# Local attention: sums on VectorE, a PSUM bank for the norms, layernorm operations from PSUM, and a new order on four engines

**Profile.** One profiled execution on the slowest core, in us unless ns is written; L12 is line 12 of the kernel. 1 busy time (PEld: TensorE's weight loads), 2 busy tenths in 40 slices (PEclk: granted clock), 3 DMA queues, 4 the chain that ended last, 5 costly groups with the idle time before them and its releaser, 6 DMA issues.

```text
span 446.2 us, 18442 instructions; the slowest of 8 cores (439.5 to 446.2 us)
## 1 busy us (share of the span) xinstructions
PE 387.9 (87%) x7636; PEld 311.6 (70%) x7636; DVE 315.4 (71%) x851; ACT 309.2 (69%) x927; POOL 218.7 (49%) x241
## 2 busy tenths in 40 slices
PE   7869887799998989898989898989899887598786
PEld 6647566577776877777877787777777776465675
DVE  2679987567573776767676767676867685998396
ACT  2559842678885887878787878888888773465350
POOL 1063352677572839494848475755555100566010
PEclk9989999999996999999999999999999999999999
DMA  6992006000034000600051005100000000000000
GB/s 158 316 327 82 1 1 189 3 5 3 3 99 142 4 1 5 225 16 4 3 199 46 1 4 192 51 3 3 4 4 3 2 2 0 2 1 0 3 1 13
DMA packets 10479, 23.72 MB, mean 53 GB/s; under 512 B 1086, under 2 KB 8476, under 8 KB 9628
## 3 DMA queue, kind: packets, MB, share of 16 engines
q1 hardware_dynamic: 10396, 22.54, 16.0%
HBM read 22.40 MB, written 0.13 MB: 50 GB/s over the span
## 4 chain that ended last, share of the span: by engine, by line
PE 56%; DVE 20%; ACT 11%; issue 7%; SPq 2%; DMA 2%; POOL 1%; DVEq 0%; ACTq 0%; POOLq 0%
PE PS L461 10%; PE PS L481 5%; PE PS L551 5%; PE PS L493 4%; PE PS L538 4%; PE PS L514 3%; PE PS L1042 3%; PE PS L1031 3%; PE PS L498 3%; PE PS L576 2%; PE PS L1015 2%; DVE xg L846 2%; DMA MSK<-in_mask 2%; DVE rt L769 2%; ACT sq L647 2%
## 5 line engine op out<-in xcount | busy, mean ns | idle before, releaser
L681 ACT ACTIVATE SH<-PS,nb,rq 128x64 f32<-128x64 f32 x192 | 75.1, 396 | 17.8 <-DVE nb L805 17.6
L937 POOL TENSOR_TENSOR qk<-t,rt 128x512 f32<-128x512 f32 x48 | 61.1, 1273 | 34.4 <-DVE t L779 32.6
L928 POOL TENSOR_TENSOR rt<-rt,LT 128x512 f32<-128x512 f32 x48 | 61.3, 1277 | 25.4 <-DVE rt L769 25.1
L461 PE MATMUL PS<-XS,WL 128*128 128x128 f32 x384 | 55.8, 290 | 3.5 <-issue 2.0
L945 POOL TENSOR_TENSOR SH<-SH,rs 128x256 f32<-128x256 f32 x48 | 29.3, 611 | 55.8 <-DVE rs L814 55.6
L461 PEld LDWEIGHTS PS<-XS,WL 128*128 128x128 f32 x384 | 48.0, 196 | 10.3 <-issue 7.8
L790 DVE TENSOR_SCALAR rq<-rn 128x4 f32<-128x4 f32 x48 | 11.7, 244 | 38.8 <-ACT rn L669 38.8
L681 ACT ACTIVATION_READ_ACCUMULATOR SH<-PS,nb,rq 128x1 f32 x192 | 37.3, 194 | 0.0
L493 PE MATMUL PS<-sq,MAT 128*128 128x256 f32 x96 | 31.0, 405 | 7.0 <-ACT sq L647 6.4
L910 POOL TENSOR_SCALAR LT<-TAB,CO 128x256 f32<-128x256 f32 x24 | 26.6, 1112 | 20.1 <-DMA MSK<-in_mask 20.1
L647 ACT ACTIVATE sq<-PS 128x512 f32<-128x512 f32 x48 | 28.6, 596 | 10.8 <-DVE rt L769 10.2
(11 more groups left out here) (193 smaller groups left out, 920.0 us busy)
## 6 DMA issues: line engine op xcount, KB each, us to landing
WL<-in_wl SPq DMA_DIRECT2D x6, 2048.0 KB, 9.4
WB<-in_w SPq DMA_DIRECT2D x8, 512.0 KB, 8.1
W<-in_f SPq DMA_DIRECT2D x6, 341.0 KB
WM<-in_wmod SPq DMA_DIRECT2D x2, 384.0 KB, 7.7
W<-in_f SPq DMA_DIRECT2D x6, 128.0 KB
TAB<-in_tabs SPq DMA_DIRECT2D x1, 512.0 KB, 7.9
WG<-in_wgu SPq DMA_DIRECT2D x2, 128.0 KB, 5.8
W<-in_f SPq DMA_DIRECT2D x6, 42.5 KB
```

The lines of the kernel that those rows point to most:

```text
L461: m = e.matmul(PS[:, n % 2, i * HALF:(i + 1) * HALF], WL[:, l % 2, w:w + P], x, start=True, stop=True)
L681: x = e.activation(pe_[:, p, u * DH:(u + 1) * DH], PS[:, B_SCORE, u * DH:(u + 1) * DH], ACT.Exp, bias=nb[:, p, u:u + 1], scale=rq[:, n % 4 ...
L928: e.tensor_tensor(x, x, table, ALU.mult).then_inc(s_t2, 1)
L937: e.tensor_tensor(qk[:, p, :], t1[:, p, :], rt[:, p, :], ALU.add).then_inc(s_add, 1)
```

**Timings so far.**

| | before |
|---|---|
| time, median of 3 runs | 450.56 us (449.01 to 452.37) |
| time of the profiled execution | 448.45 us |
| its span on the slowest core | 446.2 us (the 8 cores: 439.5 to 446.2) |
| TensorE busy | 387.9 us, 87% |
| VectorE busy | 315.4 us, 71% |
| ScalarE busy | 309.2 us, 69% |
| GpSimd busy | 218.7 us, 49% |
| chain that ended last, by engine | TensorE 56%, VectorE 20%, ScalarE 11% |

**Computes.**

```python
def attn_layer(x, Wqkv, qs, ksc, Wo):
    b, n, _ = x.shape
    qkv = x @ Wqkv
    q, k, v = jnp.split(qkv, 3, -1)
    sh = lambda t: t.reshape(b, n, HEADS, DIM_HEAD).transpose(0, 2, 1, 3)
    q, k, v = (sh(q), sh(k), sh(v))
    q = l2norm(q) * qs
    k = l2norm(k) * ksc
    ...
    q = q * cos * scale + rotate_half(q) * sin * scale
    inv = 1.0 / scale
    k = k * cos * inv + rotate_half(k) * sin * inv
    out = local_attention(q, k, v)      # windows of 32 rows; each looks at itself and the one before
    out = out.transpose(0, 2, 1, 3).reshape(b, n, INNER)
    return out @ Wo

def ffn_layer(x, g, bln, W1, b1, W2, b2):
    mu = x.mean(-1, keepdims=True)
    var = ((x - mu) ** 2).mean(-1, keepdims=True)
    xn = (x - mu) / jnp.sqrt(var + 1e-05) * g + bln
    hg = xn @ W1 + b1
    a, gate = jnp.split(hg, 2, -1)
    return a * jax.nn.gelu(gate, approximate=False) @ W2 + b2

for i in range(DEPTH):                  # 6 layers, 16 heads of 64
    x = attn_layer(shift_tokens(x), Wqkv[i], q_scale[i], k_scale[i], Wo[i]) + x
    x = ffn_layer(shift_tokens(x), ln_g[i], ln_b[i], W1[i], b1[i], W2[i], b2[i]) + x
```

**Change tried.** It does five things. The sum of an item's exponentials is no longer left by ScalarE's exponentials (`accum_out`) but computed by a reduction on VectorE. The norms get PSUM bank 5 for themselves; the products with the values use banks 2 and 3, and share bank 3 with the projected values and the hidden layer. The variance is put beside the centred rows in its bank, which therefore stay in PSUM. The layernorm's three VectorE operations become two, and the first of them writes PSUM, from which the second reads. The lists of four engines get another order. The hunks that only declare a tile or a semaphore are left out, and of the lists of VectorE and GpSimd only the new ones are shown.

```diff
@@ -433,13 +432,13 @@
                     if 0 <= n < count:
                         stage(n)
-        B_NORM, B_SCORE, B_V, B_WO, B_FFN = 2, 4, 5, 6, 7
-
-        B_VALUES = B_NORM, B_NORM + 1
+        B_V, B_SCORE, B_NORM, B_WO, B_FFN = 3, 4, 5, 6, 7
+
+        B_VALUES = B_V - 1, B_V
         def local_pe(e):
-            before = dict(values=0, norms=0, project_v=0, hidden=0)
+            before = dict(values=0, project_v=0, hidden=0)
             def project(n):
@@ -472,6 +471,8 @@
                     if before["hidden"]:
                         e.wait_ge(f_gu, 3 * before["hidden"])
+                    if before["values"]:
+                        e.wait_ge(s_oev, before["values"])
                     before["project_v"] += 1
                     w = 2 * INNER + g // 2 * 512
                     wv = WL[:, l % 2, w:w + 512].rearrange("p (a i d) -> p i a d", a=2, i=4)
@@ -486,10 +487,8 @@
                 p = n % 2
                 e.wait_ge(s_sq, n + 1)
-                if before["values"]:
-
-                    e.wait_ge(s_oev, before["values"])
-                before["norms"] += 1
+                if n:
+                    e.wait_ge(s_ln, n)
                 e.matmul(PS[:, B_NORM, 0:2 * HALF], ONES, sq[:, p, 2 * HALF:4 * HALF], start=True, stop=True)
                 for u in range(4):
@@ -524,9 +523,11 @@
                 e.wait_ge(s_pt, n + 1)
                 e.wait_ge(s_vev, n // 2 + 1)
-                e.wait_ge(s_ln, before["norms"])
-                if before["values"]:
-                    e.wait_ge(s_oev, before["values"])
+                if n:
+                    e.wait_ge(s_oev, n)
+                e.wait_ge(s_vev, before["project_v"])
+                if before["hidden"]:
+                    e.wait_ge(f_gu, 3 * before["hidden"])
                 before["values"] += 1
                 blocks_ = [(j, b, b * DH + WIN, DH if b < 3 else WIN, b * WIN) for b in range(4)]
@@ -563,8 +564,8 @@
             def variance(f):
-                e.wait_ge(f_xg, f + 1)
-                e.matmul(PS[:, B_FFN, 0:HALF], MEAN, c2[:, :], start=True, stop=True).then_inc(f_var, 1)
+                e.wait_ge(f_sq, f + 1)
+                e.matmul(PS[:, B_FFN, HALF:2 * HALF], MEAN, c2[:, :], start=True, stop=True).then_inc(f_var, 1)
             def gate(f):
@@ -626,14 +629,12 @@
                          WB[:, 2 * INNER + t * P:2 * INNER + (t + 1) * P], start=True, stop=True).then_inc(s_early, 1)
             rounds([
-                (project, 4, 0), (values, 4, -3), (scores, 4, -1), (half_centre, 1, 0), (norms, 4, 0),
-                (project_v, 4, 0), (half_variance, 1, 0), (early, 8, -1), (project, 4, 1), (values, 4, -2),
-                (scores, 4, 0), (project_out, 4, -3), (early, 8, 0), (norms, 4, 1), (project_out, 4, -2),
-                (project, 4, 2), (values, 4, -1), (early, 8, 1), (scores, 4, 1), (project_out, 4, -1),
-                (norms, 4, 2), (project_v, 4, 1), (early, 8, 2), (centre, 1, -1), (project_v, 4, 2),
-                (project, 4, 3), (early, 8, 3), (variance, 1, -1), (values, 4, 0), (project_v, 4, 3),
-                (scores, 4, 2), (early, 8, 4), (early, 8, 5), (gate, 1, -1), (hidden, 1, -1), (early, 8, 6),
-                (norms, 4, 3), (down, 1, -1), (project_out, 4, 0)],
+                (values, 4, -3), (project, 4, 0), (project, 4, 1), (half_centre, 1, 0), (scores, 4, -1), (norms, 4, 0),
+                (half_variance, 1, 0), (early, 8, -1), (values, 4, -2), (project_out, 4, -3), (project, 4, 2),
+                (project_out, 4, -2), (early, 8, 0), (project_v, 4, 0), (norms, 4, 1), (values, 4, -1), (scores, 4, 0),
+                (early, 8, 1), (project_out, 4, -1), (norms, 4, 2), (centre, 1, -1), (early, 8, 2), (project, 4, 3),
+                (variance, 1, -1), (project_v, 4, 2), (early, 8, 3), (scores, 4, 1), (gate, 1, -1), (values, 4, 0), (early, 8, 4),
+                (early, 8, 5), (norms, 4, 3), (hidden, 1, -1), (early, 8, 6), (scores, 4, 2), (project_out, 4, 0), (down, 1, -1)],
                 (half_centre, half_variance, early))
         def local_act(e):
@@ -679,8 +680,7 @@
                         e.wait_ge(s_rs, n - 1)
                 for u in (2 * h, 2 * h + 1):
                     x = e.activation(pe_[:, p, u * DH:(u + 1) * DH], PS[:, B_SCORE, u * DH:(u + 1) * DH],
-                                     ACT.Exp, bias=nb[:, p, u:u + 1], scale=rq[:, n % 4, u:u + 1],
-                                     accum_out=sm[:, p, u:u + 1])
+                                     ACT.Exp, bias=nb[:, p, u:u + 1], scale=rq[:, n % 4, u:u + 1])
                 if h:
                     x.then_inc(s_exp, 1)
@@ -708,7 +708,7 @@
             def deviation(f):
                 e.wait_ge(f_var, f + 1)
-                e.activation(rstd[:, :], PS[:, B_FFN, 0:HALF], ACT.Ln, bias=KC[:, 2:3]).then_inc(f_ln, 1)
+                e.activation(rstd[:, :], PS[:, B_FFN, HALF:2 * HALF], ACT.Ln, bias=KC[:, 2:3]).then_inc(f_ln, 1)
                 e.wait_ge(f_ln, f + 1)
                 e.activation(rstd[:, :], rstd[:, :], ACT.Exp, scale=-0.5).then_inc(f_rs, 1)
@@ -749,14 +749,13 @@
                 quant_sign(e, 2 + n)
             rounds([
-                (norms, 4, -1), (exps_high, 4, -2), (evac_v, 4, -1), (evac_early, 8, -2), (evac, 4, -3),
-                (squares, 4, 0), (magnitudes, 2, 0), (exps_low, 4, -1), (norms, 4, 0), (half_square, 1, 0),
-                (exps_high, 4, -1), (evac_early, 8, -1), (evac_v, 4, 0), (half_deviation, 1, 0), (evac, 4, -2),
-                (evac_early, 8, 0), (squares, 4, 1), (exps_low, 4, 0), (norms, 4, 1), (exps_high, 4, 0),
-                (evac_v, 4, 1), (evac, 4, -1), (evac_early, 8, 1), (magnitudes, 2, 1), (squares, 4, 2),
-                (exps_low, 4, 1), (exps_high, 4, 1), (evac_early, 8, 2), (spread, 1, -1), (norms, 4, 2),
-                (evac_early, 8, 3), (evac_v, 4, 2), (deviation, 1, -1), (gate_table, 1, -1), (squares, 4, 3),
-                (evac, 4, 0), (evac_early, 8, 4), (gates, 1, -1), (exps_low, 4, 2), (evac_early, 8, 5)],
+                (norms, 4, -1), (exps_high, 4, -2), (evac_early, 8, -2), (squares, 4, 0), (evac, 4, -3), (magnitudes, 2, 0),
+                (squares, 4, 1), (exps_low, 4, -1), (half_square, 1, 0), (exps_high, 4, -1), (evac_early, 8, -1), (evac, 4, -2),
+                (half_deviation, 1, 0), (norms, 4, 0), (evac_early, 8, 0), (squares, 4, 2), (evac_v, 4, 0), (norms, 4, 1),
+                (evac, 4, -1), (exps_low, 4, 0), (evac_early, 8, 1), (magnitudes, 2, 1), (exps_high, 4, 0), (spread, 1, -1),
+                (norms, 4, 2), (evac_early, 8, 2), (deviation, 1, -1), (squares, 4, 3), (evac_early, 8, 3), (evac_v, 4, 2),
+                (gate_table, 1, -1), (exps_low, 4, 1), (evac, 4, 0), (exps_high, 4, 1), (evac_early, 8, 4), (gates, 1, -1),
+                (exps_low, 4, 2), (evac_early, 8, 5)],
                 (evac_early, magnitudes, half_square, half_deviation))
         def local_dve(e):
@@ -811,6 +810,9 @@
                 e.wait_ge(s_exp, n + 1)
                 if n >= 2:
                     e.wait_ge(s_pn, n - 1)
+                e.tensor_reduce(sm[:, p, 0:4], pe_[:, p, 0:4 * DH].rearrange("p (u k) -> p u k", u=4),
+                                AX.X, ALU.add).then_inc(s_sm, 1)
+                e.wait_ge(s_sm, n + 1)
                 e.reciprocal(rs[:, p, 0:4], sm[:, p, 0:4]).then_inc(s_rs, 1)
             def turn(n):
@@ -832,20 +834,16 @@
                     i = e.tensor_tensor(RM[r, a:a + HALF], PS[r, B_WO, 0:HALF], XS[r, l % 2, a:a + HALF], ALU.add)
                 i.then_inc(f_mid, 1)
-            def gains(f):
-
-                l = f // 2
-                e.wait_ge(f_sq, f + 1)
-                e.tensor_scalar(xg[:, :], PS[:, B_FFN, 0:HALF], CO[:, l * NV + C_G:l * NV + C_G + 1], None,
-                                ALU.mult).then_inc(f_xg, 1)
-
             def normed(f):
                 l = f // 2
                 e.wait_ge(f_rs, f + 1)
-                e.tensor_tensor(xg[:, :], xg[:, :], rstd[:, :], ALU.mult).then_inc(f_n, 1)
+                scaled = PS[:, B_FFN, HALF:2 * HALF]
+                e.scalar_tensor_tensor(out=scaled, in0=PS[:, B_FFN, 0:HALF],
+                                       scalar=CO[:, l * NV + C_G:l * NV + C_G + 1], in1=rstd[:, :],
+                                       op0=ALU.mult, op1=ALU.mult).then_inc(f_n, 1)
                 e.wait_ge(f_n, f + 1)
-                e.tensor_scalar(hl[:, :], xg[:, :], CO[:, l * NV + C_B:l * NV + C_B + 1], None,
+                e.tensor_scalar(hl[:, :], scaled, CO[:, l * NV + C_B:l * NV + C_B + 1], None,
                                 ALU.add).then_inc(f_h, 1)
             def gated(f):
@@ -892,14 +890,12 @@
                     quant(e, 2 + o // OPS, o % OPS)
             rounds([
...
+                (sums, 4, -2), (quantize, 7, -1), (partners, 4, 0), (join, 2, 0), (partners, 4, 1), (turn, 4, -2), (quantize, 7, 0),
```

(17 more changed lines are left out.)

**Effect.** Run time went up by 4.0%.

The changed kernel takes 468.22 us (median of 4 runs, 466.34 to 469.06), the kernel before in the same session 449.78 us (448.17 to 452.37). The ratio is 1.0398 (95% interval 1.0337 to 1.046): slower by 4%. In some executions, of the kernel before too, the cores of one half of the chip show a lower granted clock and the time is some per cent longer; the times given from here on are medians of the executions without that. The profiled execution took 466.34 us, its slowest core 464.6 us.

What follows compares the result with a forecast made beforehand. TensorE was taken to bound the local stage, its idle time there, some 20 us, being the most to win. Taking off 12 us for the gate and 2 for other waits, giving back 3.5 for new waits, gave 440 us, range 430 to 450.

Steps and rivals of the forecast that it cites:

- TensorE waits 1.0 us at the gate: Before the gate's matmuls TensorE waits for the layernorm's result, 7.1 us in 7 visits, about 1.0 us in each half layer.
- the two layernorm operations from PSUM take about 350 ns: VectorE's two layernorm operations, 930 and 665 ns in SBUF, take about 350 ns each from PSUM; chain 0.9 us shorter.
- this is worth 12 us: The wait before the gate's matmuls is gone in twelve half layers, 12 times 1.0 us, so 12 us are won.
- ScalarE loses 37 us of accumulator reads: ScalarE drops four accumulator reads an item, 4 x 194 ns, 37 us in 48 items.
- its side is worth little: ScalarE and VectorE were below TensorE, so their savings are worth little; scores-to-values chain about 0.3 us shorter an item.
- the reduction costs VectorE about 430 ns an item: VectorE gains one reduction, about 430 ns an item, 21 us, of which the layernorm gives back about 15.
- fewer turns: Norms in their own bank remove TensorE's waits on ScalarE's evacuations; values alternate with projected values and hidden layer instead.
- Its condition for ending slower: Evacuation of values, behind a table load and an exponential, delays the hidden layer 1.5 us more per half layer than saved elsewhere.
- its 457: The time in us forecast if ScalarE's evacuation of values holds up the hidden layer; chance of slower 0.14.
- the forecast of 440: Predicted kernel time in us, range 430 to 450; chance 0.68 for faster by over 1%.

**Why the prediction was wrong.**

The main cause of the loss is a stage put in another place in ScalarE's list. The load of gelu's table now has two halves of an item's exponentials between itself and the gates; these need the other table, so ScalarE loads four tables instead of two in eleven half layers, 2 x 1.28 us more each. With that one load put next to the gates the kernel took 455.6 us instead of 468.2, and the steady half layer (ten of the twelve; median of the eight cores) 22.6 us instead of 24.0, with 22.8 before the change. Two more loads in each half layer of the kernel before cost 26.9 us. The Trainium skill, page "ScalarE: Activation LUTs", section "Rules for kernel authors", says to group functions by table set and finish one set before the switch; the trace agrees, with 1283 ns for each load.

The second cause is the drain, the end of the local stage in which nothing is projected any more. VectorE's new list has the quantising of the FP4 network ahead of the layernorm there, TensorE waited 2.9 us once for the layernorm, and the last half layer took 23.0 us with the table load moved, 19.3 before. With the lists of before put back in the drain as well it took 20.5 us, TensorE's wait for the layernorm was 1.5 us, and the kernel took 449.3 us, 0.999 of before (0.9966 to 1.0015): as fast as before, no faster. That the new lists in the drain cost about 6 us is measured; that it is the quantising is read from the waits, which show 1.4 us of it.

Point by point:

- The forecast said that TensorE waits 1.0 us at the gate in each half layer, that the two layernorm operations from PSUM take about 350 ns, and that the wait goes. Right: 323 and 351 ns, and 0.4 us of wait in 180 us of the local stage instead of 7.1. That this is worth 12 us was wrong even without the loads: with the load next to the gates the steady half layer took 22.6 us, before 22.8, so about 2 us in ten came of it. TensorE now waits at other places, 0.6 us for the gated values and 0.6 us for the squares in each half layer, where it had waited 0.2 us for each. In 140 us of the local stage it stood idle for 11.0 us before and still for 9.5 (core 0 of each). A wait that is taken away ahead of one stage gives only what the next wait leaves.
- It said that ScalarE loses 37 us of accumulator reads and lies below TensorE, so that its side is worth little. This is the step that failed, twice. ScalarE was summed from what the diff adds and takes away in its operations; what its list does to the tables between them was put at nothing, and its busy time rose by 10.0 us, from 309.2 to 319.2 (290.3 with the load moved). And the 37 us were about 14: an item saved 0.3 us (by ScalarE's busy time in a half layer with the sums on either engine), not 0.78, since reads of the accumulator overlap the next exponential. That the engine had slack on average did not protect it either: its chain from load to evacuation to gates is what TensorE waited for.
- It said that the reduction costs VectorE about 430 ns an item. Right, 419. The sums on VectorE are a gain: put back on ScalarE they cost 4.7 us with two loads in the half layer, 12.3 us with four.
- It said that values in turn with projected values and the hidden layer in one PSUM bank (bank 3) are fewer turns. With the lists of before and all other parts of the change the kernel took 459.3 us, and TensorE waited 0.9 us a half layer at bank 3, where it had not before; the change was no gain without its order either.
- Its condition for ending slower named the right place: the evacuation of values behind a table load, which holds up the hidden layer. TensorE waited 1.0 us a half layer there. It counted one load ahead of the evacuation; there are two, and a third ahead of the gates. Its figure does not follow from its words: 1.5 us more in each half layer than the order saves elsewhere is 18 us over the kernel before, about 468, and one comes near its 457 only by putting the 18 us on the forecast of 440. That 468 was measured is luck: the wait there was 1.0 us and not 1.5, and a part of the loss lies in the drain.

**What to carry to other kernels.**

When stages on ScalarE are put in another order, write the table set of each function beside the list and count the switches: a preload helps only if nothing of the other set comes between it and its use, and the load that then appears stands at the line of the function that needs it, not of the preload. A list that serves a steady loop and its drain has to be read in both, since stages that are idle in the loop get their turn in the drain. And a term such as "this wait goes, so its time is won" needs the next wait behind it.

**What the runs showed of the hardware.**

A table load takes 1283 ns, and the engine goes on at once: in the changed kernel the load at 207.73 us ends at 209.01 and an exponential starts at 209.02. The Trainium skill, page "ScalarE: Activation LUTs", section "What ACT_TABLE_LOAD costs", gives a further 1380 ns of drain for each switch. The trace does not show it, and the measurement decides: the load at 201.38 starts 0.02 us after the copy ahead of it ends at 201.36.

Cores that run the same program differ by single half layers. With the load next to the gates core 0 had a span of 443.3 us and core 1 one of 454.1; of the ten steady half layers of core 1 eight take as long as core 0's to 0.3 us, and two take 25.2 us instead of 22.5. Where the first of them begins, TensorE's timeline on core 1 has a wait that ends with nothing that the profile shows:

```profile
226.64 0.43 PE L497 MATMUL PS<-MAT,sq 128*32 128x1 f32 x32 [2.69 <-issue]
```

It is as long as the half layer is too long. In the stretch behind it the granted clock is 0.93 as a mean, so part of it (228 to 232 us) was at 1.2 GHz instead of 2.4, after TensorE had stood still:

```profile
core 1: us, PE busy (x) PEld busy (x) DVE busy (x) ACT busy (x) POOL busy (x), PEclk, DMA share, GB/s
226.00:249.00 23.00, 22.13 (x538) 18.37 (x538) 15.41 (x47) 15.32 (x39) 13.67 (x13) 0.93 0.10 28
```

The DMA queue that brings instructions (q8) hints at what the wait was for: from 215.5 to 224.1 us it brought core 1 nothing, while core 0 got one packet in the same part of its program (214.3 to 222.9). The next packet on core 1 starts at 224.2, within the wait, while a layer's weights (2 MB) are being loaded; the second long half layer has a wait of 2.28 us with such a packet as well. That late instructions are the cause is not shown, and what the lower clock costs beside the wait is not either. The metric is the slowest core, so such half layers count in full.

Behind the local stage the clock makes cores differ too. With the load next to the gates and the new lists in the drain the rest of the program takes 81.8 us on core 0 and 85.4 on core 1. TensorE waits 1.62, 1.59 and 2.32 us in the second block attention on both; then core 1 has a granted clock of 0.57 as a mean from 388 to 400 us, and the same eight score matmuls take 2.08 us instead of 1.14, while core 0 keeps 1.00. With the lists of before in the drain seven of the eight cores take 81.3 to 81.5 us there. This is the larger part of what putting back these lists gave beside the last half layer, 2.6 us of 3.8 in the medians; why the clock falls on some cores alone is not shown, and each kernel has one trace.
